# A rearranged first macro, an earlier third spread of ids, and three columns of rows brought in by SyncE

## The edit

- `GATHER_ALL` goes from macros 2, 4 and 6 to macros 3, 4, 5 and 6, so one macro fewer looks its single feature up (20 products of 256 columns and 5 one-hot operations), and two more columns are transposed.
- Of tiles 3, 9 and 13 one column is no longer gathered by GpSimd. SyncE reads the 128 ids of that column into registers, eleven at a time, and starts one DMA of 512 bytes for each row, in batches between its other loads. GpSimd has 261 gathers in place of 262.
- The spread of ids multiplies float32r operands (`group_of_row`) in place of float32 ones, and the third spread comes ahead of the first look-up.
- The first look-up takes its two tables one after the other (`look_up_first`), so it needs only the first table's remainder to begin.
- The transposes of tile 0 go between the look-ups of macro 0, and ScalarE's and VectorE's orders follow; the eleventh table is rounded earlier. In later macros the single feature's look-up goes ahead of the first tile's transposes.
- Id rows have three buffers in place of two, and the output row shares its place with the weighed second layer, for which `weigh_h2` waits for the store of the output before.

```diff
-GATHER_ALL = (2, 4, 6)
+GATHER_ALL = (3, 4, 5, 6)
+BY_ROW = (3, 9, 13)
...
+def pool_columns(t, g):
+    return row_groups(t)[g][1] - (t in BY_ROW and g == len(row_groups(t)) - 1)
...
+    ID_ROWS = 3
...
+        group_of_row = sb("group_of_row", [NGR, NGR], f32r)
...
-        id_rows = [sb(f"id_rows{s}", [P, 2 * MACRO], i32) for s in range(2)]
+        single_rows = [sb(f"single_rows{s}", [P, DIM]) for s in range(SINGLES)]
+        id_rows = [sb(f"id_rows{s}", [P, 2 * MACRO], i32) for s in range(ID_ROWS)]
...
-        y_row = sb("y_row", [1, MACRO])
+        y_row = weighed_h2[0:1, :]
...
+            def load_single_rows(lo):
+                n = lo // P
+                hi = min(lo + AT_A_TIME, (n + 1) * P)
+                if n >= len(BY_ROW):
+                    return lo
+                t = BY_ROW[n]
+                first, count = row_groups(t)[-1]
+                table = tables[order[first + count - 1]]
+                if lo == n * P and n >= SINGLES:
+                    before = BY_ROW[n - SINGLES]
+                    sp.wait_ge(turned_rows, turn_no[before, len(row_groups(before)) - 1] + 1)
+                _, places = nc.values_load_multi_w_load_instructions(
+                    single_index[:, lo:hi], engines=[mybir.EngineType.SP], min_val=0, max_val=table.shape[0] - 1,
+                    skip_runtime_bounds_check_because="ids are numbers of rows, as for the gathers of GpSimd")
+                for i, at in zip(range(lo, hi), places):
+                    sp.dma_start(single_rows[n % SINGLES][i % P:i % P + 1, :], table[bass.ds(at, 1), :]
+                                 ).then_inc(single_rows_in[n], 16)
+                return hi
...
             for k in range(NO):
+                if k == len(places):
+                    sp.wait_ge(single_index_in, 16)
+                if len(places) <= k < len(places) + 2:
+                    done = load_single_rows(done)
                 load_table(k)
             for g in range(NGR):
                 load_ids(1, g)
+                if g >= ID_ROWS - 1:
+                    done = load_single_rows(done)
+                if g == ID_ROWS - 1:
+                    done = load_single_rows(done)
+                    done = load_single_rows(done)
             sp.wait_ge(lo_made, NO)
             load_weights()
             for m in range(2, MACROS):
-                load_ids(m, 0)
-                for g in range(1, NGR):
+                for g in range(NGR):
                     load_ids(m, g)
-                if m >= 3:
-                    store_y(m - 3)
+                    if m >= 3 and g == 3:
+                        store_y(m - 3)
+                    if (m, g) in look_no:
+                        done = load_single_rows(done)
+            assert done == len(BY_ROW) * P
...
-            for use, (t, g) in enumerate(turns):
+            for use, (t, g) in enumerate(by_pool):
                 r = use % RING
                 if (t, g) == (1, 0):
                     pool.wait_ge(index_in, 16)
                 if use >= RING:
-                    pool.wait_ge(turned_rows, use - RING + 1)
-                first, n = row_groups(t)[g]
-                for i in range(n):
-                    at = index_at[use] + i
+                    pool.wait_ge(turned_rows, turn_no[by_pool[use - RING]] + 1)
+                first = row_groups(t)[g][0]
+                for i in range(pool_columns(t, g)):
...
-                nc.tensor.matmul(prod[:, g % 2, :], ident[0:NGR, g:g + 1].broadcast_to([NGR, P]), first_ids_f,
+                nc.tensor.matmul(prod[:, g % 2, :], group_of_row[:, g:g + 1].broadcast_to([NGR, P]), first_ids_f,
...
+                    n, by_row = row_groups(t)[g][1], row_groups(t)[g][1] - pool_columns(t, g)
+                    if n > by_row:
+                        r = pool_no[t, g] % RING
+                        pe.wait_ge(rows_in[r], rows_due[t, g])
+                    if by_row:
+                        pe.wait_ge(single_rows_in[BY_ROW.index(t)], 16 * P)
+                    for i in range(n):
+                        seen = rows[r][:, i * DIM:(i + 1) * DIM]  if i < n - by_row else single_rows[BY_ROW.index(t) % SINGLES][:, :]
+                        done = nc.tensor.transpose(bank[:, i * P:(i + 1) * P], seen, ident[:, :])
                     done.then_inc(turned_rows, 1)
...
+            def look_up_first():
+                k, n = GROUPS[0]
+                bank = open_bank(("look", 0, 0))
+                for i in range(n):
+                    pe.wait_ge(lo_made, k + i + 1)
+                    for u in range(UNITS[0]):
+                        pe.wait_ge(hot_made, u + 1)
+                        for part in range(2):
+                            c = part * UNITS[0] + u
+                            at = (part * n + i) * MACRO
+                            seen = hot[u % HOTS][0:ROWS_P, at:at + MACRO]
+                            half = bank[:, i * MACRO:(i + 1) * MACRO]
+                            nc.tensor.matmul(half, table_hi[k + i][0:ROWS_P, c, :], seen,
+                                             start=(c == 0 and i == 0), stop=False, skip_group_check=True)
+                            last = nc.tensor.matmul(half, table_lo[k + i][0:ROWS_P, c, :], seen,
+                                                    start=False, stop=(c == CHUNKS[k] - 1), skip_group_check=True)
+                        if i == n - 1:
+                            last.then_inc(hot_used, 1)
...
-                turn_rows(2 * m)
-                if m == 0:
-                    look_up(m, 4)
                 if (m, 5) in look_no:
                     look_up(m, 5)
+                if m > 0:
+                    turn_rows(2 * m)
                 if 1 < m < LAST:
                     layer3(m - 2)
...
-            pe.wait_ge(first_ids_cast, 1)
+            pe.wait_ge(first_ids_cast, 2)
             spread_ids(0)
             spread_ids(1)
-            for g in range(EARLY):
-                look_up(0, g)
-                spread_ids(g + 2)
+            spread_ids(2)
+            look_up_first()
+            spread_ids(3)
+            look_up(0, 1)
+            for g in range(TG):
+                if g + 4 < NGR:
+                    spread_ids(g + 4)
+                turn_rows(0, g, g + 1)
+                if g + 2 < NGR - 1:
+                    look_up(0, g + 2)
             for m in range(MACROS):
...
-                    copy_turned(0, 0, 3)
-                    round_table(NO - 1)
-                    copy_turned(0, 3)
                     shift_ids(1, 0)
                     copy_looked_up(0, 4)
+                    copy_turned(0, 3)
                 else:
                     pack_both(m - 1)
                     shift_ids(m + 1, 0)
                     copy_looked_up(m, 4)
-                    copy_turned(2 * m)
                 shift_ids(m + 1, 1)
                 if (m, 5) in look_no:
                     copy_looked_up(m, 5)
+                if m > 0:
+                    copy_turned(2 * m)
...
+            shift_ids(0, 2)
             round_table(3)
-            shift_ids(0, 2)
+            copy_looked_up(0, 0)
             round_table(4)
             round_table(5)
-            copy_looked_up(0, 0)
             shift_ids(0, 3)
+            copy_looked_up(0, 1)
+            copy_turned(0, 0, 1)
             round_table(6)
             round_table(7)
-            copy_looked_up(0, 1)
             shift_ids(0, 4)
             round_table(8)
             copy_looked_up(0, 2)
+            copy_turned(0, 1, 2)
             round_table(9)
+            round_table(10)
             shift_ids(0, 5)
             copy_looked_up(0, 3)
+            copy_turned(0, 2, 3)
...
+            nc.vector.tensor_copy(group_of_row[:, :], ident[0:NGR, 0:NGR]).then_inc(first_ids_cast, 1)
...
                 if u > 0:
                     dve.wait_ge(l3_full, u)
+                    dve.wait_ge(y_out, u * 16)
                 nc.vector.tensor_scalar(weighed_h2[:, :], h2[:, 0, :], w3_sb[:, 0:1], None, ALU.mult
                                         ).then_inc(h2_half_weighed, 1)
...
-            for g in range(NGR - 1):
-                make_hot(0, g, 0, 2)
+            make_hot(0, 0, 0, 2)
+            make_rest(0)
+            make_hot(0, 0, 2, 3)
+            make_rest(1)
+            make_hot(0, 0, 3)
+            for g in range(1, NGR - 1):
                 make_rest(2 * g)
+                make_hot(0, g, 0, 1)
                 make_rest(2 * g + 1)
-                make_hot(0, g, 2)
+                make_hot(0, g, 1)
```

More of the change, by code:

```diff
@@ L54, in pair_rows, with build @@
     return rows
-def build(nc, dense_t, index_t, ids_t, tables, w1, b1, w2, b2, w3, out):
+def build(nc, dense_t, index_t, single_t, ids_t, tables, w1, b1, w2, b2, w3, out):
     f32, f32r, i32 = mybir.dt.float32, mybir.dt.float32r, mybir.dt.int32
@@ L94, in build @@
     assert all(tables[f].shape[0] == ROWS_P * c for f, c in zip(one_hot, CHUNKS)) and N2 == 2
-    EARLY = 4
```

(64 more changed lines are left out.)

## The program it belongs to

```python
e = jnp.stack([tbl_0[ids[:, 0]], ..., tbl_26[ids[:, 26]]], axis=1)   # (2048, 27, 128)
dot = jnp.einsum('bnd,bmd->bnm', e, e)
z = dot.reshape(2048, 27 * 27)[:, idx]                               # the 351 pairs i < j
h = jnp.concatenate([z, dense_ctx], axis=1)
h = jnp.maximum(h @ W_top1 + b_top1, 0.0)                            # 367 -> 512
h = jnp.maximum(h @ W_top2 + b_top2, 0.0)                            # 512 -> 256
y = h @ W_top3                                                       # 256 -> 1
```

## Where the time went without the edit

| | before |
|---|---|
| time, median of 3 runs | 363.72 us |
| profiled execution, its own time | 362.72 us |
| its span | 360.9 us |
| TensorE (PE) busy | 348.7 us, 97% |
| VectorE (DVE) busy | 241.5 us, 67% |
| ScalarE (ACT) busy | 163.3 us, 45% |
| GpSimd (POOL) busy | 256.3 us, 71% |
| indirect gathers by GpSimd | 262, 974 ns each by the mean |
| GpSimd idle before a gather | 80.9 us, of which 78.3 put down to issue |
| chain that ended last | PE 92%, DVE 5%, ACT 1%, issue 1% |

### One profiled run, no edit

The page is one execution under the profiler, slowest core; times in us unless marked ns, Lnnn a source line. Parts: engine busy times, 40 slices in busy tenths (PEclk is TensorE's granted clock), DMA queues, the critical chain, the costliest instruction groups (busy, mean ns, idle before and its releaser), DMA issues.

```text
span 360.9 us, 13652 instructions
## 1 busy us (share of the span) xinstructions
PE 348.7 (97%) x6180; PEld 312.8 (87%) x6180; DVE 241.5 (67%) x271; ACT 163.3 (45%) x345; POOL 256.3 (71%) x272
## 2 busy tenths in 40 slices
PE   4899999999999999999999999999999999998987
PEld 1778988999999999999899889999999899996876
DVE  4797997889087944989277962889548890971321
ACT  5478636463427444462535535282342734351402
POOL 6788777777777777777777777777777777777300
PEclk9999999999999999999999999999999999999999
DMA  7995448344232423344232522424332442222100
GB/s 208 257 264 133 109 104 224 82 113 118 53 84 82 119 70 81 85 113 112 58 84 57 143 70 53 114 82 119 84 81 55 121 95 53 55 58 56 34 4 1
DMA packets 17545, 35.08 MB, mean 97 GB/s; under 512 B 5778, under 2 KB 7067, under 8 KB 17488
## 3 DMA queue, kind: packets, MB, share of 16 engines
q0 software_dynamic: 8384, 17.19, 19.7%
q1 hardware_dynamic: 8560, 16.76, 17.5%
q10 hardware_dynamic: 544, 0.27, 0.3%
HBM read 34.19 MB, written 0.01 MB: 95 GB/s over the span
## 4 chain that ended last, share of the span: by engine, by line
PE 92%; DVE 5%; ACT 1%; issue 1%; DVEq 0%
PE look L362 25%; PE look L364 22%; PE prod L384 14%; PE mlp L397 11%; PE look L342 7%; PE mlp L403 7%; DVE table_lo L702 3%; PE look L463 2%; PE mlp L392 2%; DVE hot L715 1%; PE prod L333 1%; PE mlp L442 1%; ACT shifted L574 1%; PE look L403 1%; ACT emb L583 0%
## 5 line engine op out<-in xcount | busy, mean ns | idle before, releaser
L313 POOL DMA_INDIRECT rows<-in_tbl,index x262 | 255.3, 974 | 80.9 <-issue 78.3
L715 DVE TENSOR_SCALAR hot<-shifted 125x1056 fp32r<-125x1056 f32 (+3 forms) x185 | 195.6, 1104 | 79.1 <-PE look L364 70.5
L362 PE MATMUL look<-hot,table_hi 125*128 125x256 f32 x690 | 176.9, 295 | 4.0 <-DVE table_lo L702 3.4
L364 PE MATMUL look<-hot,table_lo 125*128 125x256 f32 x690 | 168.4, 282 | 0.0
L362 PEld LDWEIGHTS look<-hot,table_hi 125*128 125x128 f32 x690 | 131.0, 190 | 13.5 <-DVE table_lo L702 7.8
L364 PEld LDWEIGHTS look<-hot,table_lo 125*128 125x128 f32 x690 | 131.3, 190 | 0.2
L574 ACT ACTIVATE shifted<-id_rows,shifts 125x512 f32<-125x512 int32 (+1 forms) x78 | 50.8, 705 | 43.7 <-DVE hot L715 42.4
L583 ACT COPY emb<-look 128x256 f32<-128x256 f32 (+1 forms) x90 | 33.7, 463 | 70.3 <-PE look L364 47.9
L384 PEld LDWEIGHTS prod<-emb 128*26 128x26 f32 x4096 | 44.3, 103 | 13.6 <-issue 2.6
L384 PE MATMUL prod<-emb 128*26 128x26 f32 x4096 | 54.2, 191 | 1.2 <-issue 0.7
L397 PE MATMUL mlp<-feats_t,w_sb 128*128 128x256 f32 x168 | 39.0, 385 | 0.9 <-DVE feats_t L723 0.9
(11 more groups left out here) (52 smaller groups left out, 96.8 us busy)
## 6 DMA issues: line engine op xcount, KB each, us to landing
id_rows<-in_ids_t SPq DMA_DIRECT2D x35, 256.0 KB
rows<-in_tbl,index POOLq DMA_INDIRECT x262
emb<-in_tbl SPq DMA_DIRECT2D x5, 448.0 KB
byj<-in_tbl SPq DMA_DIRECT2D x2, 448.0 KB
w_sb<-in_tbl SPq DMA_DIRECT2D x2, 448.0 KB
emb<-in_tbl SPq DMA_DIRECT2D x1, 560.0 KB
id_rows<-in_ids_t SPq DMA_DIRECT2D x4, 128.0 KB
w_sb<-in_w SPq DMA_DIRECT2D x2, 256.0 KB
```

What stands on the lines that cost most here:

```text
L313: nc.gpsimd.indirect_dma_start(out=rows[r][:, i * DIM:(i + 1) * DIM], out_offset=None, in_=tables[order[first + i]], in_offset=bass.Indire ...
L362: nc.tensor.matmul(half, table_hi[k + i][0:ROWS_P, c, :], seen, start=(c == 0 and i == 0), stop=False, skip_group_check=True)
L364: last = nc.tensor.matmul(half, table_lo[k + i][0:ROWS_P, c, :], seen, start=False, stop=(c == CHUNKS[k] - 1), skip_group_check=True)
L715: nc.vector.tensor_scalar(hot[x % HOTS][0:ROWS_P, 0:pieces * PIECE].rearrange("p (a b) -> p a b", b=PIECE), shifted[use % 2][0:ROWS_P, 0:p ...
```

## Expected

GpSimd's gathers were taken to bound the changed kernel: 1.25 us from one gather fewer plus 2.6 us of slack gave 3.85 us, trimmed to 3.5 us for start-up waits. Predicted 360.2 us, 8 times in 10 between 358.6 and 362.2.

## Measured

New time over old: 1.0404, so slower.

The changed kernel takes 377.84 us (median; 377.07 to 378.44), against 363.9 us before: a ratio of 1.0404, 95% interval 1.037 to 1.0438 (the two medians alone give 1.038). It is slower by 14 us, where 3.5 us less had been forecast. The profiled execution has a span of 375.6 us, against 360.9 us.

A forecast was written before the change was run, and what follows sets the result against it.

The forecast's parts named there:

- SyncE's 384 small DMAs should fit between the id loads, which come about 7 us apart: SyncE: single-row DMAs expected to fit between id loads, six in a macro of some 41 us, so no loss.
- a batch of 8 us: SyncE: eleven rows outlast the id-load gap; ids over 1 us late for some 28 batches, about 390 us; slower 0.10.
- TensorE 6 us sooner: TensorE alone: earlier first product, shorter spreads and one look-up fewer would end it about 6 us sooner.
- 2 us for the first product: TensorE's start: with one table enough to begin and a shorter spread, the first product comes about 2 us earlier.
- 3 us for the spreads of ids less one for VectorE: Spreads in one pass save some 0.8 us, four times on the path, 3 us; VectorE may keep one back.
- GpSimd sets the end: After the change GpSimd's gathers set the end, TensorE waiting for rows in later macros; end moves 3.85 us, not 6.
- The slack counted at the end: Between the last gather's traffic, dying at about 339, and TensorE taking its rows at 341.57: about 2.6 us.

## Review

### Why the prediction was wrong

The forecast was 360.2 us, 3.5 us faster; the kernel became 14 us slower.

**The main cause.** At what a batch costs here, SyncE cannot bring in 128 rows as early as tile 3 needs them and still load the ids in time. A batch of eleven rows takes 2.6 us to read the ids into registers and 4.4 us to start the DMAs, 7.6 us with the id load beside it. Twelve batches stand before tile 3, some 80 us by their records (27 of reading, 52 of starting), and among them the weights and the ids of macros 1 and 2. TensorE wants tile 3's rows at about 106 us in this run, and at 96 us where two of the early batches were put off and the ids cost it only 1.4 us. The first ids of macro 2 were started at 74.06 us in the place of 58.32, ScalarE's fixed order has the copy that frees TensorE's bank behind the shift of those ids, TensorE did next to nothing from 74 to 83 us, and for the six us after it ran at the 1.2 GHz level. From the products of the second tile to those of the third the changed kernel takes 12.8 us longer than the same kernel with GpSimd gathering those rows (32.97 against 20.18 us); about 10.6 us of that are TensorE's two waits, and the rest fits the lower clock, though it was not measured apart. With SyncE's rows undone the ratio to the kernel before fell from 1.040 to 1.004, and with them added alone to the kernel before it was 1.067. With 34 of the 36 readings left out, and with them most of the register operations ahead of the single rows, but as many row DMAs, it was 1.003; whether the reading or the denser starts do it was not told apart.

**Step that failed: "SyncE's 384 small DMAs should fit between the id loads, which come about 7 us apart".** It had no row under it: the price of a batch was never worked out, and the trace of before had no such register load to price it by. The step named its own danger, a batch of 8 us, and slower times had a chance of 0.10; the measured 7.6 us is nearly that. It also had the wrong shape. It spread the lateness over 28 batches and came to 390 us. In fact macros 3 to 6 have five id loads each and 41.8 us, 8.4 us for each load, so 7.6 us fits there: with SyncE's rows for tiles 9 and 13 alone, started behind the ids of macro 1 and the weights, no ids were late. Most of the loss is a single hole in macro 1, where SyncE has twelve batches and a deadline. With one batch in the place of three behind the third id load of macro 1 the kernel was no faster (379.65 us): the hole moved to the rows of tile 3, 11.4 us.

**TensorE 6 us sooner.** Right in part. The terms of the start, 2 us for the first product and 3 us for the spreads of ids less one for VectorE, make 4 us, and with SyncE's rows undone TensorE was 3.5 us ahead at the first tile's products. That they add up so well has some luck in it: in the changed kernel the first product came 1.26 us sooner, but the first look-up ended only 0.41 us sooner (15.33 against 15.74), as products come 0.21 us apart up to about 13.9 us in both kernels and 0.12 us apart after; the third spread was done by then, and each later one took 0.57 us to the next product where 1.21 went before. What the sum left out is the price of the new order on ScalarE: in a macro that gathers its seventeenth feature, the shift of the next ids now stands between the look-up's copy and the transposes' copies, and TensorE waits 0.9 us for a bank, four times. Those 3.6 us are as much as the whole gain that was forecast: with 34 readings left out, no ids late and 261 gathers, the kernel was still not faster than before (1.003). Putting ScalarE's old order back there, in the kernel with SyncE's rows for tiles 9 and 13 alone, moved the ratio from 1.0044 to 0.9962.

**GpSimd sets the end.** Not as told. Without SyncE's rows TensorE waited for gathered rows once, 2.4 us, at tile 1, not in the later macros; at the end the last gather was issued 3.3 us before TensorE took its rows. In the changed kernel it was 10.3 us, and with 34 readings left out, where no ids are late and GpSimd has the forecast's 261 gathers, 5.6 us. The slack counted at the end was the wrong place to look: the tight place was the second tile, where TensorE had been brought forward and GpSimd had not.

The Trainium skill's page DMA: Bandwidth & Descriptors, section Issuing engine by pattern, puts indirect transfers on GpSimd and simple loads on SyncE. This case agrees with it: a column of 128 rows takes 1.25 us on GpSimd, and eleven rows about 7 us on SyncE.

### What to carry to other kernels

An engine that looks idle because it waits for buffers is not free: its lead is what keeps others fed. Before giving SyncE work, add up what it owes before each deadline, with the reading of addresses into registers in the price, and not only its mean share of a period. When an order changes on one engine, look in the fixed order of the next for what now stands ahead of the release that the first one waits for; and compare slack at every hand-over, as the end may be the loosest.

### What the runs showed of the hardware

Reading ids into SyncE's registers took 2.60 us by the median of 36 loads (1.39 to 2.70), more than half of what starting eleven DMAs took. The 33 loads of eleven ids come in two lengths: nine took 1.39 to 1.52 us and 24 took 2.59 to 2.70. The nine are those whose first id stands at a multiple of four in its column (0, 44 and 88); that this is the reason was not tried by itself. The Trainium skill's page DMA: Bandwidth & Descriptors, section Latency and other measured facts, gives a floor of about 600 ns for such a load. The shortest here, with eleven values, is 1391 ns, so the trace agrees with it as a floor.

A DMA of one row, 512 bytes with its address in a register, is recorded with 0.23 us but comes every 0.41 us; with the addresses kept in registers all along, eleven were started in 3.4 to 3.5 us.

The Trainium skill's page DMA: Bandwidth & Descriptors, section Issuing engines are not separate DMA queues, calls the sequencer's time to start a DMA usually small beside the DMA itself. For one row this case does not speak against it: with one batch in the place of three behind the third id load of macro 1, SyncE had started tile 3's last row at 106.23 us and TensorE went on at 107.36, some 1.1 us later, against 0.41 us for a start. What was lost here is SyncE's time for the first column's 128 of them one behind the other, with the reading of their addresses.

After 9 us in which TensorE did five instructions its granted clock was 0.50 from 83 to 89 us, the 1.2 GHz level, and products of 256 columns came 0.21 us apart; from 89 us on, at 1.00, they came 0.12 us apart. In the first look-up of the run, up to about 13.9 us, they also came 0.21 us apart, though the granted clock reads 1.00 there (windows 0 to 8 and 8 to 14 us).
